# Sum pieces of the down weight moved from ScalarE's attention loop to the gate and up stages of a fused layer

**Profiler page.** One profiled execution on the slowest core, in us unless ns is written; L12 is line 12 of the kernel. 1 busy time (PEld: TensorE's weight loads), 2 busy tenths in 40 slices (PEclk: granted clock), 3 DMA queues, 4 the chain that ended last, 5 costly groups with the idle time before them and its releaser, 6 DMA issues.

```text
span 4585.1 us, 61564 instructions; the slowest of 8 cores (4535.5 to 4585.1 us)
## 1 busy us (share of the span) xinstructions
PE 3967.4 (87%) x20886; PEld 1624.2 (35%) x20886; DVE 2801.5 (61%) x3008; ACT 1830.1 (40%) x2102; POOL 1108.9 (24%) x926
## 2 busy tenths in 40 slices
PE   2678887888888878999999999999999869798989
PEld 1222222222222223444444444444444324343434
DVE  1466766777767762245556888888788762535341
ACT  1245555565556552025664545554545310000000
POOL 2222222111111110001212223223322223544430
PEclk7788999999999999999999999999999989899999
DMA  9155544333332374867776666666666587887865
GB/s 151 54 155 165 157 130 132 118 116 105 105 101 87 104 166 148 266 196 229 230 225 182 208 202 200 215 203 208 204 195 212 166 263 241 250 257 240 256 204 183
DMA packets 368034, 829.31 MB, mean 181 GB/s; under 512 B 58450, under 2 KB 218484, under 8 KB 347124
## 3 DMA queue, kind: packets, MB, share of 16 engines
q1 hardware_dynamic: 282580, 607.24, 44.0%
q0 software_dynamic: 66720, 184.57, 13.4%
q10 hardware_dynamic: 18432, 33.56, 2.3%
HBM read 699.43 MB, written 146.82 MB: 185 GB/s over the span
## 4 chain that ended last, share of the span: by engine, by line
PE 43%; DVE 17%; DMA 16%; DVEq 8%; issue 8%; ACT 4%; POOL 2%; ACTq 1%; POOLq 0%; SPq 0%
PE pair L757 12%; PE pair L666 12%; PE pair L493 5%; DMA arena<-wuT 4%; PE pair L646 4%; DMA wdq_s<-arena 3%; DVE mx L835 3%; PE pair L560 2%; DVE arena L1011 2%; DMA arena<-h_s 2%; DMA arena<-wdT 2%; PE pair L546 2%; DMA y<-arena 2%; DMA arena<-wgT 2%; PE pair L564 1%
## 5 line engine op out<-in xcount | busy, mean ns | idle before, releaser
L666 PE MATMUL pair<-arena 128*128 128x512 f16 x7168 | 1570.1, 381 | 74.6 <-ACT arena L1307 38.2
L666 PEld LDWEIGHTS pair<-arena 128*128 128x128 f16 x7168 | 700.3, 98 | 943.9 <-issue 119.9
L757 PE MATMUL pair<-arena 128*128 128x512 fp8e4 x3584 | 803.6, 387 | 110.7 <-DVE arena L1141 36.8
L1266 ACT ACTIVATE arena<-arena,zerov,wsinv 128x1024 int16<-128x1024 f32 x384 | 466.5, 1234 | 719.9 <-PE pair L666 283.4
L1214 ACT ACTIVATE arena<-pair 128x1024 bf16<-128x1024 f32 x544 | 550.5, 1021 | 357.3 <-PE pair L550 356.1
L835 DVE TENSOR_REDUCE mx<-pair 128x2 f32<-128x1024 f32 x384 | 466.8, 1223 | 152.1 <-PE pair L518 146.4
L757 PEld LDWEIGHTS pair<-arena 128*128 128x128 f16 x3584 | 353.7, 99 | 560.4 <-issue 157.9
L1623 POOL TENSOR_TENSOR arena<-arena 128x1024 f32<-128x1024 f32 x96 | 252.6, 2631 | 780.1 <-DVE arena L1023 780.1
L493 PE MATMUL pair<-arena 128*128 128x512 bf16 x1536 | 376.7, 402 | 70.1 <-DVE arena L824 30.1
L1023 DVE TENSOR_TENSOR arena<-pair,arena 128x1024 f32<-128x1024 f32 x192 | 234.4, 1221 | 279.5 <-PE pair L666 226.1
L1568 POOL TENSOR_TENSOR arena<-arena 128x512 f32<-128x512 f32 x80 | 102.0, 1275 | 1133.5 <-ACT arena L1203 1122.2
(11 more groups left out here) (130 smaller groups left out, 4207.9 us busy)
## 6 DMA issues: line engine op xcount, KB each, us to landing
arena<-wgT SPq DMA_DIRECT2D x256, 512.0 KB, 4.2
arena<-wuT SPq DMA_DIRECT2D x256, 512.0 KB, 5.2
arena<-wdT SPq DMA_DIRECT2D x256, 512.0 KB, 5.3
arena<-wdq_s SPq DMA_DIRECT2D x112, 1024.0 KB, 7.1
h_s<-arena POOLq DMA_DIRECT2D x128, 512.0 KB, 5.6
arena<-h_s POOLq DMA_DIRECT2D x128, 512.0 KB, 7.6
arena<-x SPq DMA_DIRECT2D x32, 1024.0 KB, 6.9
y<-arena SPq DMA_DIRECT2D x16, 1024.0 KB, 9.3
```

The source lines that it names most:

```text
L666: ins = t.matmul(dst[:, e * 512:(e + 1) * 512], w[:, c * 128:(c + 1) * 128], x[:, c * 1024 + e * 512:c * 1024 + (e + 1) * 512], start=firs ...
L757: ins = t.matmul(dst[:, e * 512:(e + 1) * 512], h[:, cc * 256 + e * 128:cc * 256 + (e + 1) * 128], wdb[m % 3][:, c * 512:(c + 1) * 512], s ...
L1266: return s.activation(out, src, AF.Identity, bias=zerov[:], scale=scale)
```

**Starting point.**

- time, median of 3 runs: 4599.73 us (4592.03 to 5045.95)
- span of the profiled execution, slowest core: 4585.1 us
- spans of the eight cores: 4535.5 to 4585.1 us
- mean granted TensorE clock, die 0 and die 1: 0.946 and 0.947
- TensorE matmuls busy: 3967.4 us (87%)
- VectorE busy: 2801.5 us (61%)
- ScalarE busy: 1830.1 us (40%)
- sum pieces on ScalarE in the attention loop (L1227): 176, from 203.3 to 1760.2 us
- sum pieces on ScalarE in gate and up (L1286): 80, from 2025.4 to 2414.1 us

**Reference program.**

```python
def _quant_weight(w):
    scale = jnp.mean(jnp.abs(w)) + EPS
    return jnp.clip(jnp.round(w / scale), -1.0, 1.0), scale

def _quant_act(x):
    s = jnp.max(jnp.abs(x), axis=-1, keepdims=True) / 127.0 + EPS
    return jnp.clip(jnp.round(x / s), -128.0, 127.0), s

def _qlinear(x, w):
    wq, ws = _quant_weight(w)
    xq, xs = _quant_act(x)
    return jnp.einsum('bsi,oi->bso', xq, wq) * xs * ws

xn = _layernorm(x)                       # x: 2048 x 2048 on each core
ffn = _qlinear(silu(_qlinear(xn, w_gate)) * _qlinear(xn, w_up), w_down)   # inner width 8192
y = x + attention(xn) + ffn              # 32 heads, 8 key heads, rope, causal
```

**Modification.** The 48 pieces of down leave the attention loop. Of its units, those of row blocks 2 to 10 now have two ScalarE sum pieces instead of three, those of blocks 11 to 14 still have three, and those of block 15 have none. All 128 pieces of down are summed in gate and up, six a stage in stages 0 to 20 and two in stage 21. The mean of down is therefore closed in stage 22 instead of stage 16, and the 64 rounding jobs lie in stages 23 to 63 instead of 17 to 63.

```diff
-GD_N = [0, 2] + [3] * 14
+GD_N = [0, 2] + [2] * 9 + [3] * 4 + [0]
...
-NA = 16
+NA = 22
+ND = 6
...
         if st < NA:
-            for k in range(5):
-                at["a", 5 * st + k] = len(at)
+            for k in range(ND * st, min(ND * st + ND, 128)):
+                at["a", k] = len(at)
...
             if st == NA:
-                v.wait_ge(s_pc, PIECE["a", 79] + 1)
+                v.wait_ge(s_pc, PIECE["a", 127] + 1)
...
-            col = k if k < 128 else 128 + k
-            s.activation(wpg, wpg, AF.Abs, accum_out=wsums[:, col:col + 1]).then_inc(s_abs)
+            s.activation(wpg, wpg, AF.Abs, accum_out=wsums[:, k:k + 1]).then_inc(s_abs)
...
-            s.activation(stg[r % 3], stg[r % 3], AF.Abs, accum_out=wsums[:, 304 + k:305 + k]).then_inc(s_pc)
+            s.activation(stg[r % 3], stg[r % 3], AF.Abs, accum_out=wsums[:, 256 + k:257 + k]).then_inc(s_pc)
...
             if st < NA:
-                for k in range(3):
-                    absum_down(5 * st + k)
+                for k in range(ND * st, min(ND * st + 3, 128)):
+                    absum_down(k)
...
             if st < NA:
-                for k in range(3, 5):
-                    absum_down(5 * st + k)
+                for k in range(ND * st + 3, min(ND * st + ND, 128)):
+                    absum_down(k)
...
-                    y.dma_start(wpg, pre_src(wg_d, k) if k < 128 else pre_down(k - 128)).then_inc(d_pg, 16)
+                    y.dma_start(wpg, pre_src(wg_d, k)).then_inc(d_pg, 16)
...
-        y.wait_ge(s_abs, 176)
+        y.wait_ge(s_abs, 128)
...
             if st < NA:
-                for k in range(5 * st, 5 * st + 5):
-                    stage_load(("a", k), pre_down(48 + k))
+                for k in range(ND * st, min(ND * st + ND, 128)):
+                    stage_load(("a", k), pre_down(k))
```

**Forecast.** TensorE was taken to bound gate and up (busy 111 of 115 us); in attention it waits in turn on VectorE and ScalarE. The terms summed as 4600 - 18 - 10 + 8 = 4580 us, range 4548 to 4608.

**After the run.** Slower: a run takes 0.92% more time than it did.

The time rose from 4597.77 us (median of 10 runs) to 4641.73 us (median of 10). Three of the ten executions before and one of the ten after ran slow, with cores at a lower granted clock, so the comparison goes by the others: their ratio is 1.0092, with a 95% interval of 1.0052 to 1.0132. That is slower by a small but clear amount, some 42 us, where 4580 us was forecast.

A forecast was written before the change was run, and what follows sets the result against it.

The forecast's parts named there:

- The sum pieces taken from the last row block: Last attention row block: 12 sum pieces leave, taking ScalarE's down-weight loads and the pieces' work off the chain; 18 us gained.
- The high DMA share: Last row block: loads of the output weight hold the DMA engines at 0.78, with TensorE at 89 of 115 us.
- The pieces taken from blocks 2 to 10: Attention blocks 2 to 10: 36 pieces leave ScalarE; a third of TensorE's 32 us wait for projection copies goes, 10 us.
- The cost in gate and up: Gate and up: ten staged pieces per sum stage and denser rounding jobs, expected mostly hidden behind TensorE; 8 us lost.
- The way named for the other side: Gate and up: denser jobs or the tenth piece make TensorE wait 0.8 us in each of 60 stages; 48 us, 4620 us.

**Why the prediction missed.**

**Main cause.** Delaying the rounding jobs of the down weight by six stages packs the same 64 jobs into 41 stages instead of 47, and VectorE, which takes its instructions in order, then makes TensorE wait. Stages 23 to 62 rose from 1017 to 1052 us (mean of the cores), and with the jobs delayed alone, nothing else changed, they rose to 1048 us. With VectorE's work in the jobs cut, TensorE's wait for VectorE in these stages fell from 51 us to under 1 and the stages to 978 us. Stages with two jobs that follow a stage with two, of which there were none before, took 29.4 us against 24.8 us for a stage with one job after one.

**The sum pieces taken from the last row block: 18 us forecast, 10 to 12 measured there.** The block took 10.0 us less after the change, and 11.6 us less when the attention part of the change was put alone into the kernel before. The mechanism was right: ScalarE's loads of the down weight (9.5 us) and the pieces (2.7 us) had stood on the chain of waits in this block (mean of the cores), and went from it. The size was high: the lines that the prediction reads add up to 14 us with the pieces' own work, and nothing in them gives 18. The high DMA share named beside them gave little: it fell from 0.78 to 0.69 in the window read, and TensorE was busy for 90.8 us there instead of 89.4. The four blocks ahead of it, whose number of pieces is unchanged, took 4 to 5 us less, and why is open. Together the last five blocks gave 13.9 us, and 16.5 us with the attention part alone.

**The pieces taken from blocks 2 to 10: 10 us forecast, 4 measured.** These blocks took 3.7 us less after the change and 3.8 us less with the attention part alone. TensorE's wait for ScalarE's copies of the projections, of which a third was to go, was read in a window that reaches into block 14. Within blocks 2 to 10 it was 23.4 us on the mean of the cores, 22.7 us after the change and 23.6 us with the attention part alone. The wait was named after the engine that ended it, but that engine was not late because of sum pieces.

**The cost in gate and up, 8 us in all: the failed step.** It was argued that VectorE would go from 95 to about 99 us busy in 115 and that most of the rest would hide. Measured, the parts are +34.8 us in stages 23 to 62, +10.2 us in stages 0 to 15 and -4.4 us in stages 16 to 22, which lost their jobs: 40.6 us, five times the forecast. Less the 16 us of attention, and with about 4 us of small changes elsewhere, that is the rise of 29 us in the mean span. The time, which is that of the slowest core, rose by 0.92%, some 42 us (35 us in the two profiled executions). How the slowest core comes to lose more than the mean is open.

*Why busy shares misled.* A stage with no rounding job takes 24.2 us (seen with the jobs delayed alone), so before the change 40 stages stood at 1017 us instead of 968, and the 55 jobs in them cost 49 us, 0.9 us each. Of VectorE's time each takes 4 us (one operation of 1.2 us and four of 0.7 us), so most of it did hide. After the change the same stretch holds 62 jobs, and the seven more cost 34.8 us, 5 us each. VectorE was busy for 23 us more in the stretch and waited 18 us more for stores (mean of the cores): most of what the further jobs asked of VectorE came out as time, though it was busy for only 83% of the stretch on average. The mean price of a job was no guide to the price of the next.

*What in a job costs.* Three kernels made from the one after separate it. The table has stages 23 to 62, mean of the eight cores, in us; half of the time at the lower clock is lost.

| kernel | stretch | VectorE busy | VectorE waits for stores | TensorE waits for VectorE | TensorE waits for ScalarE | at the lower clock |
|---|---|---|---|---|---|---|
| before | 1017.1 | 844.3 | 31.5 | 31.3 | 6.1 | 15.8 |
| after | 1051.9 | 867.6 | 49.6 | 50.8 | 13.2 | 31.6 |
| after, VectorE's part of a job cut | 977.6 | 748.0 | 32.1 | 0.5 | 7.8 | 3.4 |
| after, ScalarE's part of a job cut | 1049.3 | 864.8 | 51.7 | 51.9 | 11.7 | 29.0 |
| after, stores left out | 1007.9 | 869.5 | 2.2 | 28.7 | 4.2 | 14.1 |

Cutting four of VectorE's five operations in a job to an eighth of their width took 120 us of busy time from VectorE in the stretch, 17 us from its wait for stores, and 74 us from the stretch. Cutting ScalarE's two pieces of a job to an eighth took some 90 us of busy time from ScalarE and 2.6 us from the stretch. Leaving out the stores, and with them VectorE's wait until the job before has landed in memory, took 44 us. So what counts in a job is the time VectorE is held by it, working or waiting, and not ScalarE's time. ScalarE's waits for the hand-over of the rounded pieces, 150 us after the change against 75 us before, look far larger in the list of waits; with ScalarE's part cut they rose to 179 us, and the stretch did not grow. How the 44 us divide between the wait and the traffic of the stores was not tried. The clock has its share: TensorE's longer waits came with twice the time at the lower level, 8 of the 34.8 us.

The hand-over is long for two reasons. In a job followed through the trace, by stage 47 of the kernel after, GpSimd issues the first store 3.6 us after VectorE has ended the last form, behind its own multiplication and the wait for a corner addition ahead of that. Then the second store is issued at 3237.6 us and VectorE released at 3243.9. The Trainium skill, in DMA: Bandwidth & Descriptors, "Anatomy of one DMA — SWDGE (gpsimd) path", gives a fixed part of about 2.0 us plus bytes over 436 GB/s, which for 256 KB would be an estimate of 2.6 us. The median landing here was 5.1 us for those stores and 6.2 us for the 192 KB ones, so in this stretch (DMA share 0.69) the measurement stands and it is about twice as long.

*The tenth piece in the sum stages.* It was foreseen as a risk and priced with the rest. With six sums a stage put into the kernel before, stages 0 to 15 took 23.8 us more. ScalarE's wait for up weights rose from 29.7 to 69.0 us on the slowest cores. Even with nine pieces a stage it had waited 39.1 us for down pieces there, so the three staging buffers had little slack, and the sum pieces stand ahead of the weights of the following stage in the same ring.

**The way named for the other side was what happened, in sum.** It was put at 0.8 us of waiting in each of 60 stages, 48 us in all, 4620 us. Measured, the loss was 40.6 us and not even: 0.87 us a stage on the mean of stages 23 to 62, with 29.4 us for each of the five two-after-two stages and 25.2 us for a stage with two jobs after one. That the mean agrees with the 0.8 us is luck, and the median time, 4641.73 us, was above the 4620 us named. The trace before could have given a part of the price. A stage after a two-job stage took 26.2 us in it against 24.8 otherwise; with the old mean of each pattern, and the two effects added up for two in a row (an estimate of 26.5 us), the new pattern of stages 24 to 62 costs 13 us more than the old one, and 35.4 us were measured.

**What to carry to other kernels.**

When periodic side work is packed more densely, do not price it at the engine's average load. Group the stages of the old trace by what they and the stage ahead of them carry: here that gives 13 us where 8 were put for all of gate and up, and it is still far too low, because the worst pattern of the new schedule (two doubles in a row) was not in the old trace. Then count what it costs if nothing hides: seven more jobs in the stretch at 4 us of VectorE's work each are 28 us, with the waits for buffers on top (18 us more here); 34.8 us were measured. Count for an in-order engine the time that it is held, waits for buffers included; another engine's long waits may cost nothing. Moving work out of one stage is two changes: where it leaves, and what it pushes later; here 16 us gained at one end were paid with 35 us at the other, and a move of the 12 pieces of the last row block alone was not tried.

**What the runs showed of the hardware.**

VectorE's first form operation (128 x 512 fp8, two inputs) takes 0.69 us, and up to 2.68 us where it meets GpSimd's multiplication of two SBUF tiles; the rounding operation ahead of it takes 1.22 us, and up to 3.15 us. On the slowest core of the kernel after, 28 of the 64 first form operations took longer than 0.8 us, and each of them started while such a multiplication ran; of the 36 short ones none did. The two source listings of the kernel after (durations min/median/max in ns):

```profile
L1049 DVE TENSOR_SCALAR arena<-arena x64: 1215/1220/3149, 2624.0 to 3670.9; 128x2048 fp8e4<-128x2048 int16 x64
```

```profile
L1051 DVE TENSOR_TENSOR arena<-arena x64: 691/693/2679, 2625.3 to 3672.3; 128x512 fp8e4<-128x512 fp8e4 x64
```

One such meeting, where the form operation ends 0.54 us after the multiplication:

```profile
3227.07 1.22 DVE L1049 TENSOR_SCALAR arena<-arena 128x2048 fp8e4<-128x2048 int16 x1
...
3227.30 3.21 POOL L1623 TENSOR_TENSOR arena<-arena 128x1024 f32<-128x1024 f32 x1 [4.76 <-DVE arena L1024]
...
3228.38 2.67 DVE L1051 TENSOR_TENSOR arena<-arena 128x512 fp8e4<-128x512 fp8e4 x1
```

This agrees with the Trainium skill, SBUF — State Buffer, "SBUF: two separate sides", by which a VectorE instruction with two SBUF inputs and a GpSimd instruction that reads SBUF need one shared pair of ports, which the one that starts first holds for its whole instruction. Summed over stages 23 to 62, the excess over the median of these two operations and the two of the gate and up shares (L943) was 78 us before and 74 us after (mean of the cores): about a tenth of VectorE's busy time there, but not what the change added.

The cost of the tenth staged piece was not steady. Kernels whose code is the same up to stage 15 took 410.8, 411.5, 423.1 and 425.0 us for stages 0 to 15, while three with five sums a stage stayed within 4 us of each other. The spread is between cores of one execution too: in the third of the four, four cores took 407 to 413 us and the other four 432 to 438. In the two faster executions TensorE waited some 25 us for ScalarE's copies in these stages, in the two slower ones 33 and 34 us, and the time at the lower clock was 10 and 9 against 18 and 18 us (mean of the cores). Why the cores differ is open.
